# A 1-core attention and mixture-of-experts block: first scores ahead of later tiles' products, Newton chains on GpSimd

## What was changed

The scores of images 0 and 1, their maxima and the transposed scores of image 0 now stand ahead of the last patch tile's product and of the tokens, latents and projections of the second pair, on PE and accordingly on DVE and ACT. The patch products of tiles 4 and 5 go to `psY` in place of `ring`. Eight chains of Newton's steps run on POOL (`scales`), after three DVE instructions that set their start (`seeds`); two norm chains before the loop and the last one, in the expert stage, stay on DVE. Several moments, embeddings and normalisations move by one or two images in the orders of DVE, ACT and POOL; `x2_norm` moves from odd images to the following even ones, ahead of that image's `maximum` on DVE. Lines that only declare or rename semaphores are left out.

```diff
-            return ring[1][0:width(t), (t % 2) * 512:(t % 2) * 512 + C]
+            return ring[1][0:width(t), (t % 2) * 512:(t % 2) * 512 + C] if t < 4 else psY[0:width(t), 0:C]
...
+        CHAINS = ((1, 3), (3, 6), (Z_COL[2], Z_COL[3]), (Z_COL[3], Z_COL[4] + 1), (H_COL[9], Z_COL[5] + 1),
+                  (0, 4), (H_COL[12], NCOL), (4, 8))
+        THIRD = (5, 7)
...
+        def chain_columns(k):
...
+            first, last = CHAINS[k]
+            w = TW if k < 2 else T
+            arrays = (mv3, rstd3, offset3, nt3) if k in THIRD else (mv, rstd, offset, nt)
+            return (w, slice(first, last)) + arrays
...
+            scaling = Steps(pool, pool_step)
...
+            def scales(k):
...
+                w, at, _, r, o, newton = chain_columns(k)
+                v, yy, t = newton[0:w, 0, at], r[0:w, at], newton[0:w, 1, at]
+                pool.wait_ge(seeds_ready, k + 1)
+                for _ in range(3):
+                    scaling.then(pool.tensor_tensor(t, yy, yy, ALU.mult))
+                    scaling.then(pool.tensor_tensor(t, t, v, ALU.mult))
+                    scaling.then(pool.tensor_scalar(t, t, -0.5, 1.5, ALU.mult, ALU.add))
+                    scaling.then(pool.tensor_tensor(yy, yy, t, ALU.mult))
+                pool.tensor_tensor(o[0:w, at], o[0:w, at], yy, ALU.mult).then_inc(scales_ready, 1)
...
+            scales(0)
...
-            scaling = Steps(pool, pool_step)
...
-            def patch_scales(first, n, chain):
-            patch_scales(1, 3, 1)
...
             embeddings(1)
-            patch_scales(4, 2, 2)
+            scales(1)
+            scales(2)
...
             embeddings(2)
-            embeddings(3)
...
                     weights_low(n // 3)
-                if n in (2, 4):
-                    embeddings(n // 2 + 3)
+                if n == 1:
+                    scales(3)
+                if n == 2:
+                    embeddings(3)
+                    embeddings(4)
+                if n == 3:
+                    scales(4)
+                if n == 4:
+                    embeddings(5)
+                if n == 5:
+                    scales(5)
+                if n == 6:
+                    scales(6)
+                if n == 9:
+                    scales(7)
...
                 w = width(t)
-                act.wait_ge(ln2_ready, t + 1)
+                if t < 2:
+                    act.wait_ge(ln2_ready, t + 1)
+                else:
+                    act.wait_ge(scales_ready, (3, 4, 4, 5)[t - 2])
...
                 after(act, xt_ps, g)
-                act.wait_ge(ln_ready, (2 * g + 1) // TILE + 1 if 2 * g + 1 < 12 else 5)
+                if g == 0:
+                    act.wait_ge(ln2_ready, 2)
+                else:
+                    act.wait_ge(scales_ready, (3, 3, 4, 5, 5, 7, 7)[g - 1])
...
             values_out(0)
-            embeddings_normalised(2)
-            embeddings_normalised(3)
-            normalised(1)
-            high_x(1)
-            high_latents(1)
...
                     weighted_out(n - 1)
+                if n == 0:
+                    normalised(1)
+                    embeddings_normalised(2)
+                    exponentials(0)
+                    high_x(1)
+                    high_latents(1)
+                if n in (6, 8, 10, 12):
+                    if n in (6, 10):
+                        act.wait_ge(scales_ready, 6 if n == 6 else 8)
+                    x2_norm(n // 2 - 3)
...
                         qk_out(g, 0)
-                    if n in (2, 4):
-                        embeddings_normalised(n // 2 + 3)
+                    if n == 2:
+                        embeddings_normalised(3)
+                        embeddings_normalised(4)
+                    if n == 4:
+                        embeddings_normalised(5)
...
                     inhibition_exp(0)
-                exponentials(n)
-                if n in (5, 9):
-                    act.wait_ge(ln3_ready, n // 4)
-                if n in (5, 7, 9, 11):
-                    x2_norm(n // 2 - 2)
+                if n > 0:
+                    exponentials(n)
...
                 if n == 1:
-                    act.wait_ge(ln3_ready, 3)
+                    act.wait_ge(ln3_ready, 1)
...
-            def patch_seeds(first, n):
...
+            def seeds(k):
...
+                w, at, m, r, o, newton = chain_columns(k)
...
                 step.join()
+                step(dve.tensor_scalar(o[0:w, at], one_col(m[0:w, at, 0:1]), -1.0, None, ALU.mult))
+                step.then(dve.tensor_scalar(newton[0:w, 0, at], one_col(m[0:w, at, 1:2]), EPS, None, ALU.add))
+                dve.tensor_scalar(r[0:w, at].bitcast(I32), newton[0:w, 0, at].bitcast(I32), -0.5, RSQRT_SEED,
+                                  ALU.mult, ALU.add).then_inc(seeds_ready, 1)
...
                 if t:
-                    dve.wait_ge(scale_ready, 1 if t < 4 else 2)
+                    dve.wait_ge(scales_ready, 1 if t < 3 else 2)
...
             patch_moments(2)
-            patch_moments(3)
-            patch_seeds(1, 3)
+            seeds(0)
...
             dve.sem_inc(ln2_ready, 1)
+            patch_moments(3)
...
             embedding_moments(1)
-            attention_weights_low()
...
             norm_chain(H_COL[0], Z_COL[1] + 1)
-            dve.sem_inc(ln_ready, 1)
...
             dve.sem_inc(ln2_ready, 1)
-            embedded(2)
-            embedding_moments(2)
+            attention_weights_low()
+            patch_moments(4)
...
-            def third_norm(first, n):
+            def third_aggregates(first, n):
...
+            def third_norm(first, n):
+                third_aggregates(first, n)
...
             low_x(0)
-            patch_moments(4)
...
             patch_moments(5)
-            patch_seeds(4, 2)
+            seeds(1)
+            embedded(2)
+            embedding_moments(2)
...
             low_latents(0)
-            embedded(3)
-            embedding_moments(3)
+            tokens_in(1)
+            token_moments(3, 6)
+            seeds(2)
...
             qk_out(0, 3)
-            tokens_in(1)
-            token_moments(3, 6)
-            norm_chain(Z_COL[2], Z_COL[3] + 1)
-            dve.sem_inc(ln_ready, 1)
-            dve.sem_inc(ln2_ready, 2)
+            embedded(3)
+            embedding_moments(3)
+            dve.wait_ge(tiles_set, 5)
+            maximum(0)
...
             embedded(4)
-            embedded(5)
-            low_x(1)
+            maxima_out(0)
...
             embedding_moments(4)
-            embedding_moments(5)
-            low_latents(1)
...
             step.then(dve.reciprocal(temp[:, 1:2], temp[:, 0:1]))
-            dve.wait_ge(tiles_set, 5)
-            maximum(0)
-            maxima_out(0)
...
                     third_moments(n - 2)
+                if n in (6, 8, 10, 12):
+                    if n in (6, 10):
+                        dve.wait_ge(scales_ready, 6 if n == 6 else 8)
+                    x2_norm(n // 2 - 3)
...
                     logits(0)
+                if n == 0:
+                    maxima_out(1)
+                    embedded(5)
+                    low_x(1)
+                    embedding_moments(5)
+                    low_latents(1)
...
                     combined(0)
-                if n + 1 < NI:
+                if n > 0 and n + 1 < NI:
...
                     maxima_out(n + 1)
-                if n == 0:
+                if n == 1:
...
                     token_moments(6, 9)
-                if n == 1:
-                    norm_chain(H_COL[6], Z_COL[4] + 1)
-                    dve.sem_inc(ln_ready, 1)
-                    dve.sem_inc(ln2_ready, 1)
-                if n == 2:
+                    seeds(3)
+                if n == 3:
...
                     token_moments(9, 12)
-                if n == 3:
-                    norm_chain(H_COL[9], Z_COL[5] + 1)
-                    dve.sem_inc(ln_ready, 1)
-                    dve.sem_inc(ln2_ready, 1)
+                    seeds(4)
...
                 if n in (5, 9):
-                    third_norm(n - 5, 4)
-                if n in (5, 7, 9, 11):
-                    x2_norm(n // 2 - 2)
+                    third_aggregates(n - 5, 4)
+                    seeds(5 if n == 5 else 7)
...
                     token_moments(12, NI)
-                if n == 7:
-                    norm_chain(H_COL[12], NCOL)
-                    dve.sem_inc(ln_ready, 1)
+                    seeds(6)
...
                 pe.wait_ge(pT_ready, t + 1)
-                after(pe, z_ready, t - 1)
+                after(pe, z_ready, t - 1 if t < 4 else (1 if t == 4 else t))
...
                 pe.wait_ge(xn_ready, 2 * g + 2)
-                after(pe, mdiag_ready, 2 * g - 2)
+                after(pe, mdiag_ready, 2 if g == 1 else 2 * g - 2)
...
                 after(pe, mdiag_ready, n)
-                if n < 2:
-                    pe.wait_ge(xl_ready, 2)
+                if n == 0:
+                    pe.wait_ge(xl_ready, 1)
...
```

(39 more changed lines are left out.)

## The program it belongs to

```python
def reference(x, txt, ...):
    # x: 16 images 3x96x96 -> 36 patches of 768 values each
    z = layernorm(patches) @ W_proj + b_proj
    z = concat([cls, layernorm(z)]) + pos_emb       # 37 tokens of 256
    h = concat([z, txt])                            # 16 images x 114 tokens x 256
    # attention, 16 heads of 16, latent keys and values, causal
    n = layernorm(h)
    c_kv = n @ W_dkv.T                              # 128 latents
    q = n @ W_dq.T @ W_uq.T
    attn = softmax(where(causal, (q @ k_eff) @ c_kv.T / 4, -inf))
    h = h + concat_heads((attn @ c_kv) @ v_eff)
    # 8 experts, 256 wide, every expert on every token, weighted
    n = layernorm(h)
    w = routing_weights(n, Wr, temperature)         # 16 x 114 x 8
    return h + sum_e w[e] * ((silu(n @ Wg[e]) * (n @ Wu[e])) @ Wd[e])
```

## Where the time went without the edit

| | us |
|---|---|
| median of 3 runs (lowest to highest) | 481.41 (481.41 to 481.87) |
| profiled execution, its own time | 481.76 |
| profiled execution, span | 480.0 |
| PE busy in the span | 429.7 (90%) |
| DVE busy | 261.3 (54%) |
| ACT busy | 184.2 (38%) |
| POOL busy | 135.1 (28%) |
| PE busy from 40 to 60 us, at a granted clock of 0.84 | 15.1 of 20 |
| PE busy from 60 to 70 us, at a granted clock of 0.71 | 7.6 of 10 |
| PE busy from 120 to 140 us, at a granted clock of 0.91 | 16.3 of 20 |
| PE busy from 240 to 480 us, at a granted clock of 1.00 | 232.9 of 240 |

### One profiled run, no edit

How to read it: one execution, slowest core, us unless ns; L and a number is a source line. 1 busy time by engine, 2 the same in 40 slices (tenths; PEclk the granted TensorE clock), 3 DMA queues, 4 the chain that set the end, 5 groups by cost and what they waited for, 6 DMA issues and landing times.

```text
span 480.0 us, 9042 instructions
## 1 busy us (share of the span) xinstructions
PE 429.7 (90%) x3579; PEld 365.6 (76%) x3579; DVE 261.3 (54%) x621; ACT 184.2 (38%) x312; POOL 135.1 (28%) x155
## 2 busy tenths in 40 slices
PE   3969688899888899868899999999999999999994
PEld 2758457677666778547789998999999999999993
DVE  2657655665756756552857842647435344453433
ACT  4222324454634546224377333642323233332330
POOL 3233220223031210403463331322323223232230
PEclk9997879999989999979999999999999999999999
DMA  7730020002020020202123021211022110122101
GB/s 214 203 105 9 20 66 4 1 11 71 1 68 1 3 68 3 68 1 44 35 89 103 22 40 21 68 31 39 17 46 56 43 41 22 37 46 54 40 1 40
DMA packets 12439, 22.22 MB, mean 46 GB/s; under 512 B 1939, under 2 KB 10559, under 8 KB 12268
## 3 DMA queue, kind: packets, MB, share of 16 engines
q1 hardware_dynamic: 12396, 21.63, 17.1%
HBM read 19.09 MB, written 1.93 MB: 44 GB/s over the span
## 4 chain that ended last, share of the span: by engine, by line
PE 75%; DVE 11%; issue 6%; ACT 4%; DMA 2%; POOL 1%; POOLq 0%; DVEq 0%; SPq 0%; ACTq 0%
PE ring L85 11%; PE ring L87 11%; PE ring L86 11%; PE ring L1347 6%; PE ring L1351 5%; PE proj_a L85 4%; PE proj_a L87 3%; PE proj_a L86 3%; PE trans L85 3%; PE trans L87 3%; PE trans L86 3%; PE psY L1412 3%; PE ring L1271 2%; DVE mx L951 2%; DMA wproj<-in_W_proj 2%
## 5 line engine op out<-in xcount | busy, mean ns | idle before, releaser
L588 POOL TENSOR_TENSOR hf<-sg,wu 128x456 f32<-128x456 f32 x64 | 74.7, 1171 | 154.4 <-DVE wu L1159 113.7
L85 PE MATMUL ring<-x2h,expert_w_hi 128*128 128x456 f32 x256 | 94.5, 369 | 2.1 <-DVE wu L1159 2.1
L87 PE MATMUL ring<-x2l,expert_w_hi 128*128 128x456 f32 x256 | 94.6, 369 | 0.0
L86 PE MATMUL ring<-x2h,expert_w_lo 128*128 128x456 f32 x256 | 94.5, 369 | 0.0
L1159 DVE TENSOR_TENSOR wu<-ring,wb 128x456 f32<-128x456 f32 x64 | 40.1, 632 | 86.0 <-PE ring L87 72.3
L775 ACT ACTIVATE sg<-ring 128x456 f32<-128x456 f32 x64 | 35.3, 552 | 108.6 <-PE ring L87 108.3
L1166 DVE TENSOR_TENSOR hl<-hf,hh 128x456 fp32r<-128x456 f32 x64 | 52.8, 834 | 23.0 <-ACT hh L782 21.9
L85 PEld LDWEIGHTS ring<-x2h,expert_w_hi 128*128 128x128 f32 x256 | 48.0, 188 | 7.6 <-issue 2.5
L86 PEld LDWEIGHTS ring<-x2h,expert_w_lo 128*128 128x128 f32 x256 | 48.1, 188 | 5.0
L87 PEld LDWEIGHTS ring<-x2l,expert_w_hi 128*128 128x128 f32 x256 | 48.0, 188 | 4.8
L782 ACT CAST hh<-hf 128x456 fp32r<-128x456 f32 x64 | 36.2, 572 | 35.8 <-POOL hf L588 35.8
(11 more groups left out here) (213 smaller groups left out, 757.3 us busy)
## 6 DMA issues: line engine op xcount, KB each, us to landing
wb<-routing_rows SPq DMA_DIRECT2D x32, 228.0 KB, 3.2
stage<-in_expert_weights SPq DMA_DIRECT2D x8, 768.0 KB, 4.5
praw<-in_patches SPq DMA_DIRECT2D x5, 324.0 KB
out_tokens<-res SPq DMA_DIRECT2D x4, 384.0 KB
h<-in_txt SPq DMA_DIRECT2D x2, 616.0 KB
raw<-in_attn_weights SPq DMA_DIRECT2D x1, 1024.0 KB, 14.7
wproj<-in_W_proj SPq DMA_DIRECT2D x1, 768.0 KB, 7.7
h<-emb SPq DMA_DIRECT2D x16, 36.0 KB
```

The lines of the kernel that those rows point to most:

```text
L85: pe.matmul(out, whi, xhi, start=first, stop=False)
L86: pe.matmul(out, wlo, xhi, start=False, stop=False)
L87: return pe.matmul(out, whi, xlo, start=False, stop=last)
L588: pool.tensor_tensor(hf[m][:, :], sg[m][:, :], wu[m][:, :], ALU.mult).then_inc(hf_ready, 1)
```

## A guess before measuring

PE was taken to bound the kernel, with gains only from its idle time before 220 us: 481.4 - 1 (front) - 3 (loop waits) = 477.4 us, range 473.0 to 482.5; faster 0.69, within 0.2% 0.10, slower 0.21.

## Measured

The kernel now needs 3.1% more time.

The changed kernel takes 497.67 us (median of 4 executions, 493.37 to 500.58) against 481.64 us; the ratio is 1.031, with a 95% interval of 1.0256 to 1.0364. It is slower by about 16 us, outside the range that was given. The profiled execution after took 500.58 us, that of before 481.76 us: 18.8 us apart, 18.6 in the spans. Medians here are of all executions of a kernel, ratios only of those that were not in its slower state.

The account below looks back on a forecast made before the run.

Parts of the forecast that it names:

- GpSimd's slower chains lie between its additions and should stay hidden: Image loop: Newton chains moved from DVE to POOL were to fit between POOL's additions, at no cost to the total.
- 3 of 7.7 us of PE's waits come back: Image loop: of PE's waits, 5.5 us for divided values and 2.2 for maxima, 3 us were to be saved.
- relief on VectorE: Image loop: each 2.3 us chain ahead of a division, five times, leaves DVE; about 1.8 us saved each, partly eaten by moments.
- The front gains 1 us, with third scores at about 72 us: Front: third scores at about 72 against 75.55 us; 1 us taken, as part of the old overlap is lost.
- first scores near 50 us: Front: first scores were to start near 50 us instead of 59.90, with last patch product and second pair's latents moved behind.
- 22.0 us from first to third scores: Front: the old 15.7 us, plus 4.8 from second pair's transposes to scores, plus about 1.5 of patch product.
- The strongest way to slower: Front and loop: third scores about 4 us later, POOL's chains and moved norms cancel DVE's saving; 484 us; slower overall 0.21.
- the serial front: Front: the second pair, now serial behind both images' maxima, could reach third scores about 4 us later than 75.55.

## Afterwards

### Why the prediction was wrong

**The main cause.** The change is slower because work that the image loop waits for was put into queues behind long work. In the profiled execution 15.8 of the 18.6 us are lost at three places in the loop. GpSimd's chains of Newton's steps stand behind a 3.5 us subtraction for the expert weights (4.8 us lost between images 5 and 6, 6.8 between images 10 and 11). The second expert's weights are asked for behind rows that GpSimd now makes only in image 2 (4.2 us at image 4, with a wait for a chain). With nothing changed but these two orders, the loss from image 3 to image 15 fell from 15.6 to 5.2 us in the profiled executions, and the median of all executions from 497.67 to 486.92 us, beside 481.64 and 481.43 for the kernel before. Of the 5.2 us, 4.4 are lost between images 10 and 11, where a chain is still waited for. With the old front and only the loop's chains on GpSimd, the kernel took 490.25 us, a ratio of 1.0136 (1.0086 to 1.0185) to the kernel before: the loop loses without the new front.

The ratios overstate what the two orders are worth. The ratio of 1.031 (1.0256 to 1.0364) is of four executions of the changed kernel at mean granted clocks of 0.944 to 0.957. With both orders changed, that of six executions at 0.960 to 0.977 is 1.0019 (0.9977 to 1.0060), but the other six, at 0.950 to 0.957, took 487.65 to 491.99 us; at such clocks (0.954 and 0.957) the changed kernel took 496.43 and 493.37 us. Whether the changed kernel's four executions met low clocks by chance, or by its longer waits, is not shown.

**"GpSimd's slower chains lie between its additions and should stay hidden": the step that failed.** Space on GpSimd was there, but what counts is when a chain ends. Before, one took 2.3 us on VectorE and its user came next. After, the chain of image 9 took 3.6 us, started 4.8 us after its seed, and ended 8.4 us after it. Its user, a norm ahead of the next maximum, waited 6.5 us; in image 4 a norm ahead of the exponentials waited 3.4 us. With the chains put ahead of the subtraction those waits fell to 3.1 and 0.3 us, and the median to 487.96 us. The Trainium skill, page "Perfetto Trace Analysis", section "Optimizing GPSIMD Operations", says to prefer other engines where possible, because GpSimd is generally slower. The trace agrees, with 3.6 us against 2.3. Queue and chain both count. With the chains first, the 4.8 us lost between images 5 and 6 were gone, but of the 6.8 between images 10 and 11, 4.4 stayed; with the loop's chains back on VectorE, 1.6 were lost there.

**A DMA order that the prediction didn't look at.** The diff leaves the order of DMA issues alone, and the prediction has no term for it. But tile 3's embedding moved on GpSimd from ahead of the loop into image 2, and the weights that come behind its rows went from 65.47 to 100.31 us. ScalarE waited 2.2 us for them. With the request moved ahead of those rows alone, the loss at image 4 fell from 4.2 to 1.8 us. The kernel then took 490.77 us (ratio 1.0130, 1.0050 to 1.0210), but most of that gain is not the weights': 6.6 of the 9.0 us between the two profiled executions were there at image 3.

**"3 of 7.7 us of PE's waits come back": right as far as it went.** PE's wait for the divided values fell from 5.5 to 2.7 us. But relief on VectorE was booked without the new waits: that for the routing logits, behind one of these norms on ScalarE, rose from 1.2 to 5.3 us, and that for q and k on ScalarE from 3.6 to 6.2.

**"The front gains 1 us, with third scores at about 72 us": the sum held at full clock, its terms did not.** The prediction put first scores near 50 us. They came at 50.22, but between about 45 and 52 us in the profiled executions of this kernel and five others with the same front, so the close hit is luck. It put 22.0 us from first to third scores: 15.7 as before, 4.8 from the second pair's transposes to scores, and 1.5 of patch product. In an execution with the same front code, at a granted clock of 1.00 from 55 to 75 us, the stretch took 22.1 us (44.96 to 67.02), which is luck too: the patch product took 2.7, transposes to scores 8.8, with the pair's q and k projections in them, and the rest 10.6. In the changed kernel's execution the stretch took 27.6 us (50.22 to 77.78), at 0.55 and 0.79. The 24 projections of the second pair, nothing else, took 5.4 us against 3.2. By image 3 the changed kernel was 3.0 us behind the kernel before, and that other execution 9.3 us ahead of it, on the same front code.

**The clock as a share of the loss.** PE's busy time grew by 10.2 us for the same matmuls. From 180 to 190 us, with the wait of 5.3 us for the routing logits in it, the granted clock was 0.68, and from 120 to 130 us, with a wait of 3.0 us for q and k, 0.66; in the kernel before it was 1.00 in both stretches, with other images' work in them. Behind the first wait it was 0.50, which is 1.2 GHz, from 184 to 190 us, behind the second 0.50 from 124 to 128. The Trainium skill, page "TensorE: Matmul & The Clock Gate", section "HAM oscillation", says that a PE which waits between bursts of work is throttled again and starts the next burst at the lower clock. The trace agrees: each of these two waits cost its length, and matmuls at 1.2 GHz behind it.

**The strongest way to slower, as named, was half right.** It priced the serial front at 4 us (2.2 came, at the third scores) and let GpSimd's chains and the moved norms cancel the 3 us that VectorE's relief was to bring. At the waits for the chains 4.8 and 6.8 us were lost, so 484 us was still 14 too low.

### What to carry to other kernels

When work moves to an engine with time to spare, look not at that engine's busy share, but at what stands ahead of the work in its queue, and at when the result is first needed. Then put the short, awaited work ahead of the long work that nobody waits for yet. When one producer moves, follow each in-order queue that waits for it, DMA issue queues too, even where the diff doesn't show them. Moving a serial piece of TensorE's work earlier should be priced at both levels of the clock.

### What was not expected of the hardware

TensorE's order in the front is the same in six of the kernels here. From image 0's maxima transpose to image 2's it took 24.1 us in one profiled execution, 26.9 in three and 31.1 in two, with granted clocks from 55 to 65 us of 1.00, 0.83 and 0.53 to 0.55. The executions of the kernel with both orders changed spread over 12 us, with mean clocks of 0.977 to 0.950, while those of the kernel before stayed within 478.1 to 485.7 us. What decides at which clock an execution passes the front is not shown by these runs and stays open.
